# A state-space block with a mixture of experts on one core: the order of each body rewritten, the ranking of experts in two operations fewer

## The chip, the cores and the metric

One core of one Trainium2 chip runs the whole program. The time is the device time of one execution in microseconds (us); each version is run three times and the median is given. The engines are TensorE (PE; its weight loads are PEld), VectorE (DVE), ScalarE (ACT), GpSimd (POOL) and the DMA queue of SyncE (SP). Each runs its own list of instructions in order, and they wait for one another through semaphores.

## The reference

Sixteen sequences of 256 tokens with 256 features go through two residual layers, each followed by a layer norm. The parts that matter, in short:

```python
# layer 1, a selective scan
x = rmsnorm(resid) * norm_w
skip = x @ W_skip.T;  x = silu(causal_conv4(x @ W_in.T) + conv_b)      # 512 channels
delta = softplus(x @ W_d1.T @ W_d2.T + b_d2)
B, C = x @ W_Bm.T, x @ W_Cm.T                                         # 16 states
h_t = exp(delta_t * A) * h_{t-1} + (delta_t * x_t) * B_t;  y_t = sum_n h_t[n] * C_t[n]
out = resid + ((y + x * W_D) * silu(skip)) @ W_out.T;  x = layernorm(resid + out)
# layer 2, eight experts of which two count, and a shared one
probs = softmax(x @ gate_w.T); the two largest, divided by their sum, are `combine`
out = sum_e combine_e * ((silu(x @ w_gate_e) * (x @ w_up_e)) @ w_down_e) + sigmoid(..) * shared(x)
x = layernorm(x + out)
```

## The kernel before, in words

**Bodies and stages.** The work is a pipeline written out in full. `run(body)` makes a body for g = -2 to 17 on every engine. Body g runs up to five stages for different sequences: R (load and RMS statistics of g+2), P (projections, convolution, softplus for q = g+1), S (the scan of g), F (out projection, layer norm and start of the experts for f = g-1), T (the rest of the experts for e = g-2). So bodies -2 and -1 only fill the pipeline (the head), bodies 0 to 15 scan, and bodies 16 and 17 only empty it (the tail).

**What a body does.** The scan of one sequence is 32 steps, k = 0 to 31, each of two states of one block of 128 channels (512 elements a partition). For step k ACT writes the decays, `decay(k)` (L1201, two Exp into the PSUM tile dA[k % 2]); POOL forms the drive of two steps in one operation, `drive` (L1568, dbx, two buffers); DVE scans, `scan(k)` (L1810); then the states are multiplied by C, on POOL (`weigh`, L1578) or, where `on_vector(g, k)` says so, on DVE (`weigh`, L1822); and PE adds the product up in PSUM by four transposes (`sum_states`, three steps later, at L558). In the bodies with all five stages 6 of 32 products are DVE's and 26 POOL's. In body 0 16 are DVE's, in bodies 1 and 15 12.

**The order around the steps.** Everything else is hung between the steps. Each engine has lists `steady` and `special[g]` of entries (s, stage, work): at step s, ahead of its own operation of that step, the engine does the named work, in the order written. These lists are the order that the change rewrites. Their work, by names: `gate(f, i)` and `up(f, i)` on PE, ten of each for a sequence (six matmuls, L696), with `gate_sig` on ACT (L1240), `glu_gate` (L1742) and `glu_up` (L1754) on DVE; `hid_turn(n)` on PE (L558) and `copy_hT` on ACT (L1247); `down(n, 0 or 1)` on PE (L743); `d1`, `bc`, `d2` on PE (L617, L630, L642) with `copy_d1` and `copy_bc` on ACT; the softplus, which is `softplus_parts` (Abs and Relu, L1140 and L1141), `softplus_exp` (L1146), `softplus_one` (L1157) and `softplus_log` (L1150) on ACT, then `softplus_loss`, `softplus_positive`, `delta`, `delta_x` (L1642 to L1657) on DVE, and `copy_delta` (L1161) on ACT, which the next body's first decay waits for; `x1_turn`, `copy_x1T`, `split_x1` (L1672), after which router and gates of the next sequence may begin; `y_back` (PE) and `y_gate` (DVE, L1668); `skip` (PE, L604), `skip_sig`, `skip_silu` (L1663).

**PSUM.** Two banks, work[0] and work[1], are shared. The tables `USES` and `USES_AT[g]` list who holds which bank in which order, and `take` waits until the reader of the use before has finished.

**Ranking.** `route_top(n)` makes of the exponentials of a token's eight logits the rank of each expert: is another one greater (`gt`, L1718), is it equal (`eq`, L1719), times a lower triangle (L1723), added (L1725), summed (L1727); then the two of rank 0 and 1 are kept and scaled (L1729 to L1737). Each of the first four is 128 elements wide.

Of the kernel before, what the change touches and what calls it, by code (L numbers as in the profile page):

```python
# [56 lines left out]
def build(nc, resid, w_xin, norm_w, conv_w, conv_b, w_d1, w_d2, b_d2, w_bc, a_log, w_dd, w_out,  # L57
# [28 lines left out]
    LONG = 1e20  # L86
    assert TT == 2 and KD == 2 and J == 4 and FT == 14 and TAPS == 4 and R == P and NX == 8 and CH * 5 == FEAT

    def on_vector(g, k):

        if g.base == 0:
            return k % 2 == 1
# [27 lines left out]
    with ExitStack() as ctx:  # L120
# [28 lines left out]
        lower = sb("lower", [P, NX, NX])  # L149
# [58 lines left out]
        def part(a, *shape):  # L208
# [7 lines left out]
            if len(shape) == 3:  # L216
# [7 lines left out]
        eq = part(128, TT, NX, NX)  # L224
# [3 lines left out]
        w0_in = sem("w0_in")  # L228
        wx_in = sem("wx_in")
# [7 lines left out]
        prep_conv = sem("prep_conv")  # L237
        PREP = 3
# [23 lines left out]
        d2_read = sem("d2_read")  # L262
        sp_exp = sem("sp_exp")
# [32 lines left out]
        RT2 = 10  # L296
# [32 lines left out]
            ("d1", 0, "P", 1, d1_read, 1, 1),  # L329
            ("bc", 1, "P", 1, bc_read, 1, 1),  # L330
            ("yb0", 1, "S", 0, yg_done, J, 1),
            ("d2_0", 0, "P", 1, d2_read, 8, 4),
# [9 lines left out]
                ("in0", 1, "P", 1, xa_done, 2, 1),  # L342
                ("in1", 2, "P", 1, xa_done, 2, 2),
                ("skip0", 3, "P", 1, sk_done, 2, 1),
                ("bc", 0, "P", 1, bc_read, 1, 1),
                ("d1", 5, "P", 1, d1_read, 1, 1),
                ("sp0", 1, "P", 1, dlt_done, 2, 1),
                ("d2_0", 6, "P", 1, d2_read, 8, 4),
                ("sp1", 0, "P", 1, dlt_done, 2, 2),
# [7 lines left out]
                ("d1", 0, "P", 1, d1_read, 1, 1),  # L357
                ("d2_0", 0, "P", 1, d2_read, 8, 4),
                ("bc", 1, "P", 1, bc_read, 1, 1),
                ("yb0", 1, "S", 0, yg_done, J, 1),  # L360
# [5 lines left out]
            1: [  # L366
# [9 lines left out]
                ("d1", 0, "P", 1, d1_read, 1, 1),  # L376
                ("bc", 1, "P", 1, bc_read, 1, 1),
                ("yb0", 1, "S", 0, yg_done, J, 1),
                ("d2_0", 0, "P", 1, d2_read, 8, 4),
# [15 lines left out]
                ("d1", 0, "P", 1, d1_read, 1, 1),  # L395
                ("bc", 1, "P", 1, bc_read, 1, 1),
                ("yb0", 1, "S", 0, yg_done, J, 1),
                ("d2_0", 0, "P", 1, d2_read, 8, 4),
# [11 lines left out]
                ("yb0", 1, "S", 0, yg_done, J, 1),  # L410
                ("x1T", 0, "F", -1, x1T_low, 1, 1),
# [42 lines left out]
        def uses(n):  # L454

            return USES_AT.get(n, USES)

        def last_reader(name, g):

            body, order = g.base, uses(g.base)  # L460
            i = [u[0] for u in order].index(name)
# [1733 lines left out]
```

## Time and profile before

| what | us |
|---|---|
| median of three runs | 1262.1 (1259.26 to 1263.52) |
| the profiled execution | 1257.98 |
| its span, first to last instruction | 1256.2 |
| first scan starts | 41.64 |
| bodies 3 to 11, each | about 72.5 |
| last scan to the end | about 72.4 |

The profiled execution's time is its span and 1.8 us around it. The median of the runs is 4.1 us above it. The times of bodies are taken between the first scans of neighbouring bodies.

### The profile page before, as it was taken

Reading aid. Unit: us, or ns where it says so; the run is one execution under the profiler, and the core shown is the slowest. Engines: PE = TensorE matmul, PEld = TensorE weight load, DVE = VectorE, ACT = ScalarE, POOL = GpSimd, SP = SyncE. Lnnn points to the kernel's source line nnn. Section 1 sums busy time; section 2 is a strip of 40 time slices with the busy share of each in tenths; the row PEclk is TensorE's granted clock in tenths of the full one; section 3 lists DMA queues with packets and bytes.
Section 4 is the critical chain, followed back from the end, with each engine's and each line's share of the span. In section 5 each row is a group of like instructions: output and inputs, shape, how many; then the busy total and the mean of one; then the engine's idle time right before and its main releaser. Section 6 shows DMA issues by size and latency. Waiting matters only on the chain.

```text
span 1256.2 us, 21414 instructions
## 1 busy us (share of the span) xinstructions
PE 1165.0 (93%) x7104; PEld 1022.7 (81%) x7104; DVE 1141.6 (91%) x1979; ACT 1019.7 (81%) x2299; POOL 1104.8 (88%) x660
## 2 busy tenths in 40 slices
PE   6466699999999999999999999999999999999998
PEld 4355589898888989898898888889888988878897
DVE  2898999999999999999999999999999999999853
ACT  6787688989889898988889897888979788787542
POOL 5798979999999999999999999999999999989600
PEclk8677899999999999999999999999999999999999
DMA  7403040312204040220404022140402213040000
GB/s 270 145 22 130 1 140 5 123 40 70 91 11 152 1 140 22 93 69 26 136 2 152 10 94 68 32 130 3 150 10 94 68 45 108 9 144 1 18 9 9
DMA packets 37150, 89.31 MB, mean 71 GB/s; under 512 B 4432, under 2 KB 19248, under 8 KB 37040
## 3 DMA queue, kind: packets, MB, share of 16 engines
q1 hardware_dynamic: 36464, 87.88, 21.3%
q8 instruction: 56, 0.92, 0.3%
q14 instruction: 54, 0.44, 0.1%
q10 hardware_dynamic: 576, 0.08, 0.0%
HBM read 83.22 MB, written 4.72 MB: 70 GB/s over the span
## 4 chain that ended last, share of the span: by engine, by line
PE 40%; DVE 29%; ACT 10%; issue 10%; POOL 9%; DMA 1%; DVEq 0%; ACTq 0%; SPq 0%; POOLq 0%
DVE pr L1810 9%; PE yT L558 8%; PE ops L743 7%; PE ups L696 6%; PE gps L696 5%; POOL dbx L1568 5%; DVE dA L1810 5%; POOL pr L1578 4%; ACT dA L1201 3%; DVE hid L1754 3%; PE work L630 2%; DVE work L1628 2%; PE ups L558 2%; PE work L617 2%; PE ups L685 2%
## 5 line engine op out<-in xcount | busy, mean ns | idle before, releaser
L1568 POOL TENSOR_TENSOR dbx<-dx,Bb 128x1024 f32<-128x1024 f32 x256 | 612.0, 2391 | 14.4 <-DVE dx L1657 8.4
L1578 POOL TENSOR_TENSOR pr<-pr,Cb 128x512 f32<-128x512 f32 x394 | 501.3, 1291 | 52.5 <-DVE pr L1810 52.1
L1201 ACT ACTIVATE dA<-dlt,amat 128x256 f32<-128x256 f32 x1024 | 446.6, 474 | 87.1 <-DVE pr L1822 62.9
L1810 DVE TENSOR_TENSOR_SCAN pr<-dA,dbx 128x512 f32<-128x512 f32 x394 | 472.1, 1214 | 6.0 <-ACT dA L1201 4.4
L558 PE MATMUL yT<-idn,pr 128*128 128x128 f32 x2048 | 302.9, 279 | 13.6 <-POOL pr L1578 11.8
L558 PEld LDWEIGHTS yT<-idn,pr 128*128 128x128 f32 x2048 | 250.0, 144 | 47.4 <-POOL pr L1578 20.2
L743 PE MATMUL ops<-wdn,hT 128*128 128x256 f32 (+1 forms) x896 | 235.5, 381 | 0.0
L743 PEld LDWEIGHTS ops<-wdn,hT 128*128 128x128 f32 (+1 forms) x896 | 154.0, 190 | 11.5 <-ACT hT L1247 0.4
L1810 DVE TENSOR_TENSOR_SCAN dA<-dA,dbx 128x512 f32<-128x512 f32 x118 | 143.6, 1217 | 0.0
L696 PE MATMUL ups<-wuh,x1Th 128*128 128x352 f32 x300 | 111.8, 372 | 16.6 <-ACT hT L1247 7.1
L1754 DVE SCALAR_TENSOR_TENSOR hid<-ups,comb,hid 128x176 f32<-128x176 f32 (+1 forms) x270 | 102.0, 415 | 24.4 <-PE ups L696 22.7
L696 PE MATMUL gps<-wgh,x1Th 128*128 128x352 f32 x310 | 119.4, 385 | 2.0 <-DVE hid L1742 2.0
L1247 ACT ACTIVATE hT<-ups 128x384 f32<-128x384 f32 (+1 forms) x128 | 69.0, 539 | 43.5 <-PE ups L558 42.6
L696 PE MATMUL gps<-wgh,x1Tl 128*128 128x352 f32 x310 | 100.5, 324 | 0.0
L1240 ACT ACTIVATE hid<-gps 128x352 f32<-128x352 f32 x155 | 71.7, 462 | 35.3 <-PE gps L696 35.3
L696 PE MATMUL gps<-wgl,x1Th 128*128 128x352 f32 x310 | 100.2, 323 | 0.0
L696 PE MATMUL ups<-wuh,x1Tl 128*128 128x352 f32 x300 | 96.7, 322 | 0.0
L696 PE MATMUL ups<-wul,x1Th 128*128 128x352 f32 x300 | 96.5, 322 | 0.0
L1628 DVE SCALAR_TENSOR_TENSOR work<-xin,convw,work 128x256 f32<-128x256 f32 x186 | 80.5, 480 | 11.0 <-ACT work L1114 11.0
L696 PEld LDWEIGHTS ups<-wuh,x1Th 128*128 128x128 f32 x300 | 56.3, 188 | 40.0 <-ACT hT L1247 21.3
L1742 DVE SCALAR_TENSOR_TENSOR hid<-hid,gps 128x352 f32<-128x352 f32 x155 | 79.1, 510 | 9.9 <-ACT hid L1240 9.9
L1822 DVE TENSOR_TENSOR pr<-dA,Cb 128x512 f32<-128x512 f32 x118 | 81.1, 688 | 1.7
(165 smaller groups left out, 2036.4 us busy)
## 6 DMA issues: line engine op xcount, KB each, us to landing
Bb<-bc_scratch SPq DMA_DIRECT2D x64, 512.0 KB, 4.8
Cb<-bc_scratch SPq DMA_DIRECT2D x64, 512.0 KB, 3.9
xr<-resid_dram SPq DMA_DIRECT2D x16, 256.0 KB, 2.8
x<-resid_dram SPq DMA_DIRECT2D x16, 256.0 KB, 2.8
out_dram<-ob SPq DMA_DIRECT2D x16, 256.0 KB, 4.3
wdn<-w_down_dram SPq DMA_DIRECT2D x1, 1664.0 KB, 14.3
wxin<-w_xin_dram SPq DMA_DIRECT2D x2, 512.0 KB, 5.4
hid<-w_gate_dram SPq DMA_DIRECT2D x1, 880.0 KB, 7.9
```

What stands on the lines that cost most here:

```text
L558: return mm(dst, src, idn[:], start=start, stop=stop, is_transpose=True, skip_group_check=True)
L696: last = mm(dst, x[:, k, t * P:(t + 1) * P], w[:, k, a:a + CH], start=(k == 0 and n == 0), stop=(k == KD - 1 and n == 2), skip_group_check ...
L743: last = mm(ops[:, t, :], hT[0:rows_of(p), n % TRING, m, :], wdn[0:rows_of(p), p, :], start=(p == 0), stop=(p == FT - 1), skip_group_check ...
L1201: ins = af(dA[m][:, n, :], dlt[:, par, j, :], ACT.Exp, scale=amat[:, j, ns:ns + 1])
L1240: af(hid[:, a:a + CH], gate_bank(f, i)[:, 0:CH], ACT.Tanh, scale=0.5).then_inc(g_tanh, 1)
L1568: nc.gpsimd.tensor_tensor(dbx[:, c % DRING], dx[:, gpar, j, :].unsqueeze(1).broadcast_to([P, QUAD, L]), Bb[:, qd * QUAD:(qd + 1) * QUAD, : ...
L1578: nc.gpsimd.tensor_tensor(pr[:, k % PR], pr[:, k % PR], Cb[:, n:n + 2, :], ALU.mult)\
L1628: stt(w[:, h, :], xin[:, j, tap:tap + L], convw[:, j, tap:tap + 1], w[:, h, :], ALU.mult, ALU.add).then_inc(conv_step, 1)
L1742: stt(hid[:, a:a + CH], hid[:, a:a + CH], 1.0, gate_bank(f, i)[:, 0:CH], ALU.add, ALU.mult).then_inc(g_read, 1)
L1754: last = stt(seg, up_bank(f, i)[:, a:b], comb[:, t, x:x + 1], seg, ALU.mult, ALU.mult)
L1810: nc.vector.tensor_tensor_scan(states, decays, dbx[:, c % DRING, n:n + 2, :].rearrange("p n t -> p (n t)"), 0.0, mul, add)\
L1822: tt(pr[:, k % PR], dA[k % 2][:], Cb[:, n:n + 2, :], mul).then_inc(cmul_dve, 1)
```

## The change

The arithmetic stays, but for the ranking, which is made from differences, and the first softplus. The lists of all engines are rewritten for all bodies, with lists of their own for body 2, which used the steady ones. What is not order:

```diff
     def on_vector(g, k):
         if g.base == 0:
-            return k % 2 == 1
+            return k % 16 in (1, 3, 6, 9, 11, 13, 15)
...
         USES = [
...
-            ("d1", 0, "P", 1, d1_read, 1, 1),
-            ("bc", 1, "P", 1, bc_read, 1, 1),
-            ("yb0", 1, "S", 0, yg_done, J, 1),
-            ("d2_0", 0, "P", 1, d2_read, 8, 4),
+            ("d1", 1, "P", 1, d1_read, 1, 1),
+            ("bc", 0, "P", 1, bc_read, 1, 1),
+            ("d2_0", 1, "P", 1, d2_read, 8, 4),
+            ("yb0", 0, "S", 0, yg_done, J, 1),
             ("d2_1", 1, "P", 1, d2_read, 8, 8),
...
-            pe.wait_ge(w0_in, 16 * 4)
+            pe.wait_ge(id_in, 16)
...
# softplus_parts on ACT
+                    if g.base == -1:
+                        af(spz[:, j, :], w, ACT.Abs, bias=bd2[:, j:j + 1]).then_inc(d2_read, 2)
+                        return
...
# new on DVE, used in the head alone
+                def first_relu(i):
+                    dve.wait_ge(d2_read, 4 * i + 4)
+                    for h in range(2):
+                        j = 2 * i + h
+                        ts(dx[:, qar, j, :], halves(f"d2_{i}", q)[:, h, :], bd2[:, j:j + 1], 0.0,
+                           ALU.add, ALU.max).then_inc(relu_done, 1)
...
# route_top on DVE
-                        tt(gt[:], other, own, ALU.is_gt).then_inc(rt2, 1)
-                        tt(eq, other, own, ALU.is_equal).then_inc(rt2, 1)
+                        tt(diff, other, own, ALU.subtract).then_inc(rt2, 1)
                         return
...
-                        tt(eq, eq, lower[:].unsqueeze(1).broadcast_to([P, TT, NX, NX]), ALU.mult).then_inc(rt2, 1)
-                    elif n == 2:
-                        tt(gt[:], gt[:], eq, ALU.add).then_inc(rt2, 1)
+                        tt(gt[:], diff, least[:].unsqueeze(1).broadcast_to([P, TT, NX, NX]), ALU.is_ge).then_inc(rt2, 1)
...
+                def least_step():
+                    dve.wait_ge(wf_in, 16 * 5)
+                    ts(least[:], least[:], -TINY, TINY, ALU.mult, ALU.add).then_inc(prep_least, 1)
```

The steady lists, cut to what the text speaks of (DVE, then ACT, then PE; the first of each pair of minus and plus is before):

```diff
# DVE
-                    (20, "F", lambda: split_x1()),
-                    (25, "S", lambda: y_gate(g, par, 0)),
-                    (26, "S", lambda: weigh(25)),
-                    (28, "P", lambda: (softplus_loss(0), softplus_positive(0))),
-                    (28, "P", lambda: delta(0)),
-                    (28, "P", lambda: delta_x(0)),
-                    (31, "P", lambda: (softplus_loss(1), softplus_positive(1), delta(1), delta_x(1))),
+                    (18, "F", lambda: split_x1()),
+                    (26, "S", lambda: (weigh(25), y_gate(g, par, 0))),
+                    (27, "F", lambda: (glu_up(f, 0), glu_gate(f, 2))),
+                    (28, "F", lambda: glu_up(f, 1)),
+                    (29, "P", lambda: softplus_loss(0)),
+                    (30, "P", lambda: softplus_positive(0)),
+                    (30, "F", lambda: glu_up(f, 2)),
+                    (30, "S", lambda: y_gate(g, par, 1)),
+                    (30, "P", lambda: delta(0)),
+                    (31, "P", lambda: (softplus_loss(1), softplus_positive(1), delta_x(0), delta(1), delta_x(1))),
# ACT
-                    (28, "P", lambda: softplus_log(0)),
-                    (28, "F", lambda: copy_hT(f, 0)),
-                    (28, "P", lambda: softplus_log(1)),
-                    (31, "P", lambda: (softplus_one(1), copy_delta(0))),
+                    (30, "P", lambda: softplus_exp(1)),
+                    (30, "F", lambda: copy_hT(f, 0)),
+                    (31, "P", lambda: softplus_log(0)),
+                    (31, "T", lambda: ln2_norm(e, par, 0)),
+                    (31, "P", lambda: softplus_one(1)),
+                    (31, "F", lambda: copy_hT(f, 1)),
+                    (31, "P", lambda: softplus_log(1)),
+                    (32, "P", lambda: copy_delta(0)),
# PE
-                    (19, "F", lambda: x1_turn()),
-                    (23, "P", lambda: (d1(0), d1(1))),
-                    (24, "P", lambda: bc(0)),
-                    (25, "P", lambda: bc(1)),
-                    (25, "P", lambda: d2(0)),
-                    (27, "F", lambda: (gate(f, 2), up(f, 0))),
-                    (28, "F", lambda: up(f, 1)),
-                    (29, "F", lambda: hid_turn(f, 0)),
+                    (16, "T", lambda: (down(e, 4, 1), hid_turn(e, 6), down(e, 5, 0), up(e, 9))),
+                    (16, "P", lambda: in_proj(1, 0)),
+                    (16, "F", lambda: x1_turn()),
+                    (21, "P", lambda: d1(0)),
+                    (22, "P", lambda: (bc(0), d1(1))),
+                    (24, "P", lambda: d2(0)),
+                    (25, "P", lambda: bc(1)),
+                    (26, "F", lambda: gate(f, 2)),
+                    (27, "F", lambda: (up(f, 0), up(f, 1), gate(f, 3), hid_turn(f, 0))),
```

In the head (body -1) ACT's list puts `conv_sig(1)` ahead of `cast_last` (the cast of the last weight part, L1073), with `rms_sqrt` between the two `conv_sig`; `skip_sig(q, qar, 0)` comes after the logarithms and `skip_sig(.., 1)` goes to body 0, as do both `skip_silu`. PE does the skip products around the d1, bc and d2 products instead of ahead of them, all four of these at steps 29 and 30. In body 0 DVE does 14 products instead of 16, and `y_back(.., 1)` with `y_gate(.., 1)` goes on to body 1. In body 1 PE does one half of a skip product and `y_back(f, 1)` ahead of the last sum of the body before, where it did all four halves of the two skip products. Of the next sequence's experts body 15 does gates 0 to 3 and ups 0 to 2 (before: gates 0 to 4 and ups 0 to 3); body 16 does gate 0 (before: gates 0 to 2 and ups 0 and 1), and body 17 the rest.

## Rows read from the trace of the kernel before

**Rows 1.** First part of the page: busy time, share of the span, instructions.
```profile
span 1256.2 us, 21414 instructions
PE 1165.0 (93%) x7104; PEld 1022.7 (81%) x7104; DVE 1141.6 (91%) x1979; ACT 1019.7 (81%) x2299; POOL 1104.8 (88%) x660
```

**Rows 2.** Busy time by stretch (start:end, length): bodies 0, 1, 6, 15, tail.
```profile
core 0: us, PE busy (x) PEld busy (x) DVE busy (x) ACT busy (x) POOL busy (x), PEclk, DMA share, GB/s
41.64:105.82 64.18, 39.80 (x176) 30.49 (x177) 61.91 (x75) 51.54 (x114) 58.00 (x33) 0.69 0.23 74
105.82:179.06 73.24, 58.64 (x328) 49.57 (x327) 66.64 (x104) 54.68 (x128) 62.63 (x37) 0.89 0.19 66
469.29:541.85 72.56, 71.03 (x446) 62.81 (x445) 69.99 (x124) 62.67 (x144) 69.64 (x43) 1.00 0.22 70
1122.86:1183.80 60.94, 58.11 (x385) 53.02 (x384) 60.01 (x104) 45.84 (x104) 58.16 (x34) 1.00 0.06 19
1183.80:1250.00 66.20, 66.09 (x394) 60.88 (x392) 28.35 (x79) 24.56 (x47) 1.27 (x1) 1.00 0.03 9
```

**Rows 3.** Waits inside body 6 (469.29:541.85): DVE's, then POOL's longest.
```profile
DVE hid L1754 <- PE ups L696: 1.1, 3, 0.6
DVE sk L1668 <- PE work L558: 0.6, 1, 0.6
DVE hid L1742 <- ACT hid L1240: 0.3, 1, 0.3
...
POOL pr L1578 <- DVE pr L1810: 2.7, 1, 2.7
```

**Rows 4.** Timeline of DVE in body 6: the ranking, and the scan after it.
```profile
518.84 0.29 DVE L1718 TENSOR_TENSOR gt<-ups,exs 128x128 f32<-128x128 f32 x1
519.04 0.29 DVE L1719 TENSOR_TENSOR ups<-ups,exs 128x128 f32<-128x128 f32 x1
519.24 1.22 DVE L1810 TENSOR_TENSOR_SCAN pr<-dA,dbx 128x512 f32<-128x512 f32 x1
...
522.05 0.28 DVE L1725 TENSOR_TENSOR gt<-gt,ups 128x128 f32<-128x128 f32 x1
522.25 1.23 DVE L1810 TENSOR_TENSOR_SCAN dA<-dA,dbx 128x512 f32<-128x512 f32 x1
```

**Rows 5.** Timeline of DVE in body 6: products of the softplus between scans.
```profile
536.71 0.68 DVE L1642 SCALAR_TENSOR_TENSOR work<-work,spz 128x512 f32<-128x512 f32 x1
537.42 0.69 DVE L1647 TENSOR_TENSOR work<-dx,work 128x512 f32<-128x512 f32 x1
538.22 0.70 DVE L1653 TENSOR_TENSOR work<-xin,work 128x512 f32<-128x512 f32 x1
```

**Rows 6.** Timeline of ACT in body 6: the logarithms and their two table loads.
```profile
527.98 1.28 ACT L1150 ACT_TABLE_LOAD   x1
529.28 0.64 ACT L1150 ACTIVATE xin<-spz 128x512 f32<-128x512 f32 x1
529.95 0.60 ACT L1247 ACTIVATE hT<-ups 128x512 f32<-128x512 f32 x1
530.44 0.62 ACT L1150 ACTIVATE xin<-spz 128x512 f32<-128x512 f32 x1
531.09 1.28 ACT L1201 ACT_TABLE_LOAD   x1
532.38 0.87 ACT L1201 ACTIVATE dA<-dlt,amat 128x256 f32<-128x256 f32 x2
```

**Rows 7.** Timeline of the head, ACT and one row of DVE.
```profile
17.12 0.60 ACT L1119 ACTIVATE spz<-work 128x512 f32<-128x512 f32 x1 [0.98 <-DVE work L1628]
18.37 1.66 DVE L1628 SCALAR_TENSOR_TENSOR gps<-xin,convw,gps 128x256 f32<-128x256 f32 x4
20.67 1.67 ACT L1073 ACTIVATE wuh<-hT 128x1760 fp32r<-128x1760 f32 x1 [2.56 <-DMA hT<-w_up_dram]
22.25 0.58 ACT L1119 ACTIVATE spz<-gps 128x512 f32<-128x512 f32 x1
...
31.37 0.50 ACT L1141 ACTIVATE dx<-dA,bd 128x256 f32<-128x256 f32 x1
31.72 0.66 ACT L1146 ACTIVATE spz<-spz 128x512 f32<-128x512 f32 x1
...
40.17 0.60 ACT L1161 ACTIVATE dlt<-work 128x510 f32<-128x510 f32 x1 [0.65 <-DVE dx L1657]
```

**Rows 8.** Waits from 105.8 to 125 us, the start of body 1.
```profile
ACT yTs L1182 <- PE yT L558: 3.0, 1, 3.0
DVE pr L1810 <- ACT dA L1201: 2.6, 1, 2.6
```

**Rows 9.** Chain that ended last, where it has gone over to PE (start, length).
```profile
1170.07 1.13 DVE pr L1810
1171.74 1.22 PE gps L696 x6
1172.97 0.96 PE ups L696 x6
...
1179.52 0.86 PE ops L743 x4
```

More of the change, by code:

```diff
@@ L456, in uses, with last_reader @@
             return USES_AT.get(n, USES)
-        def last_reader(name, g):
+        def last_reader(name, g, gr):
             body, order = g.base, uses(g.base)
-            i = [u[0] for u in order].index(name)
+            i = [(u[0], body + u[3]) for u in order].index((name, gr.base))
             mine = order[i][1]
@@ L821, in body @@
+                    (30, "S", lambda: y_back(g, 1)),
+                    (30, "F", lambda: (up(f, 2), down(f, 0, 0))),
+                    (31, "F", lambda: (hid_turn(f, 1), down(f, 0, 1))),
                 ]
@@ new lines, in body @@
+                        (16, "P", lambda: in_proj(1, 0)),
+                        (16, "F", lambda: x1_turn()),
+                        (16, "P", lambda: in_proj(1, 1)),
+                        (16, "T", lambda: (down(e, 5, 1), down(e, 6, 0), hid_turn(e, 7), down(e, 6, 1))),
+                        (17, "F", lambda: gate(f, 0)),
+                        (17, "T", lambda: down(e, 7, 0)),
+                        (17, "F", lambda: router(0)),
+                        (17, "T", lambda: down(e, 7, 1)),
@@ new lines, in body @@
+                        (18, "T", lambda: (up(e, 9), down(e, 5, 1))),
+                        (18, "F", lambda: x1_turn()),
+                        (19, "T", lambda: down(e, 6, 0)),
+                        (20, "F", lambda: gate(f, 0)),
+                        (21, "T", lambda: (hid_turn(e, 7), down(e, 6, 1))),
+                        (22, "T", lambda: (down(e, 7, 0), down(e, 7, 1))),
+                        (23, "F", lambda: (router(0), router(1))),
+                        (24, "S", lambda: y_back(g, 0)),
@@ new lines, in body @@
+                        (21, "F", lambda: gate_sig(f, 0)),
+                        (22, "S", lambda: copy_yT(g, 1)),
+                        (22, "P", lambda: conv_sig(1)),
+                        (23, "S", lambda: weigh_direct(3)),
+                        (23, "F", lambda: route_exp()),
+                        (24, "R", lambda: normalise(r, 1)),
+                        (24, "F", lambda: gate_sig(f, 1)),
+                        (24, "P", lambda: copy_d1()),
+                        (25, "P", lambda: copy_bc()),
@@ new lines, in body @@
+                        (24, "F", lambda: (route_top(2), glu_gate(f, 1), route_top(3))),
+                        (25, "F", lambda: route_top(4)),
+                        (26, "F", lambda: route_top(5)),
+                        (26, "S", lambda: y_gate(g, par, 0)),
+                        (26, "F", lambda: route_top(6)),
+                        (27, "S", lambda: weigh(26)),
+                        (27, "F", lambda: glu_up(f, 0)),
+                        (28, "F", lambda: (glu_gate(f, 2), glu_up(f, 1))),
@@ new lines, in body @@
+                        (30, "P", lambda: softplus_loss(0)),
+                        (30, "S", lambda: y_gate(g, par, 1)),
+                        (30, "F", lambda: glu_up(f, 2)),
+                        (30, "P", lambda: softplus_positive(0)),
+                        (30, "S", lambda: weigh(29)),
+                        (30, "P", lambda: delta(0)),
+                        (31, "P", lambda: (softplus_loss(1), delta_x(0), softplus_positive(1), delta(1), delta_x(1))),
+                    ],
@@ L1938, in body @@
+                    2: [
+                        (0, "T", lambda: glu_gate(e, 3)),
+                        (2, "T", lambda: (glu_up(e, 3), glu_gate(e, 4))),
+                        (4, "T", lambda: glu_gate(e, 5)),
+                        (4, "S", lambda: (weigh(3), skip_silu(g, par, 0))),
+                        (5, "T", lambda: (glu_up(e, 4), glu_gate(e, 6))),
+                        (6, "S", lambda: skip_silu(g, par, 1)),
+                        (7, "F", lambda: y_gate(f, qar, 2)),
                         (8, "F", lambda: y_gate(f, qar, 3)),
+                        (8, "T", lambda: glu_up(e, 5)),
@@ new lines, in body @@
+                        (26, "T", lambda: ln2_recip(e, par)),
+                        (26, "S", lambda: (weigh(25), y_gate(g, par, 0))),
+                        (27, "F", lambda: (glu_up(f, 0), glu_gate(f, 2))),
+                        (28, "F", lambda: glu_up(f, 1)),
+                        (29, "T", lambda: ln2_shift(e, par)),
+                        (29, "P", lambda: softplus_loss(0)),
+                        (30, "P", lambda: softplus_positive(0)),
+                        (30, "F", lambda: glu_up(f, 2)),
```

1488 lines of the change are left out of this document (809 added, 679 removed).

## The prediction

> **What bounds the kernel now.** The page comes first: four engines are busy for 81 to 93% of the span, so no total names the bound [rows 1]. The table by stretch says more. In body 6, which stands for bodies 2 to 14 (ten of those 13 last 72.5 us, the others up to 0.3 more), DVE is busy for 69.99 of 72.56 us, POOL for 69.64 and PE for 71.03 [rows 2]. Three engines are within 4% of full, PE's figure flattered by matmuls that overlap. None can be waited on for long without the period growing. The view of waits then tells what the 2.57 us are in which DVE does nothing: 1.1 us in three waits for an `up` of PE, 0.6 us for the turned y of `y_back(0)`, 0.3 us for a `gate_sig`, the rest in pieces below the view's bound [rows 3]. POOL's one long wait, 2.7 us, is the other side of the same thing: the first half of the softplus stands on DVE between scans 27 and 28 in one lump, and meanwhile no scan feeds POOL. The reader is to see that DVE is the bound by a little, that 2.57 us a body is what better order can win from it, and that POOL stops any gain at about 69.64 plus its own shortest waits, some 70.0 us.
>
> The ends differ. The head, 41.64 us to the first scan, is a chain through ACT. Body 0 has DVE busy for 61.91 of 64.18 us; body 1 is loose, 66.64 of 73.24 [rows 2]. From 1171.7 us on the chain runs through PE alone, and from the last scan to 1250.0 PE is busy for 66.09 of 66.20 us [rows 2, 9]: no order can shorten the tail, it can only move PE's work into or out of it.
>
> **The ranking.** Of four operations 128 elements wide two go, in 15 bodies that matter (1 to 15). Their duration is 0.29 us, but what a body gains is the step from start to start: 519.04 to 519.24 and 522.05 to 522.25, 0.20 us each [rows 4]. So 0.40 us a body, as long as DVE is the bound. The differences now go to PSUM, `gt` went to SBUF; both kinds stand in rows 4 with the same 0.29 and 0.20, so I take nothing for it. `least_step` comes once. The Trainium skill, "VectorE: DVE Perf Modes", section "The DRAIN you can't avoid", says that the next DVE operation does not start until the pipe has emptied; by that the two would be worth 0.58 us a body. The rows show starts 0.20 us after a start that lasts 0.29, so they disagree with it and decide.
>
> **The steady order.** I walked the new lists of DVE, PE and ACT once from scan 0 of a body, with steps from start to start out of the trace: scan 1.13 us [rows 9], a half softplus product 0.6, or 0.7 to 0.8 where it needs the one before [rows 5], six matmuls of a gate or up 0.96, four of a down or projection 0.86 [rows 9]. With no wait at all DVE comes round in 69.4 to 69.6 us, which is 69.99 less the ranking. Where does it meet a late partner? I find five places: `glu_gate(5)` 0.1 us, `y_gate(2)` 0.3 (wanted at 12.1, PE has turned it at 12.4), `res_sum_up` 0.3 (22.2 against 22.5), `glu_up(8)` 0.3, and `split_x1`, which moves up to step 18. That one in full: PE has summed step 12 at 30.5 us, then come down 0.86, turn 0.33, down 0.86, up 0.96, half of `in_proj(1)` 0.86 and `x1_turn` 0.45, so 34.9, and ACT's copy makes 35.8, while DVE is there at 35.1: 0.7 us. Sum 1.7 us where there were 2.57. The waits that rows 3 name are mostly gone: `y_gate(0)` now stands behind `weigh(25)`, and both first ups have a `glu_gate` or a scan between. The softplus is spread over steps 29 to 31, so POOL's 2.7 us goes too. What d1 and bc in banks of their own do is to let `d2(0)` and `d2(1)` follow d1 in one bank while y waits in the other; `d2(1)` no longer waits for `y_gate(0)` but for ACT's reading of `d2(0)`, which ACT does three steps earlier. I price that at nothing: ACT's 10 us of idle time in a body [rows 2] cover it. If they don't, `d2(1)` is late and with it the second half of the softplus, which is the rival below.
>
> So a steady body gains 0.4 + 0.9 = 1.3 us, from 72.5 to about 71.3; 13 bodies give 16.9 us. The bounds: no wait left but POOL's, 70.0 us, is 2.5 us a body; the waits only changed places, 0.4 us.
>
> **The head.** `conv_sig(1)` started at 22.25 because ACT stood behind the cast, which waited for its DMA until 20.67; its input was ready at 18.37 + 1.66 = 20.0. Now the square root comes ahead of it instead: 17.6, two table loads of 1.3 and the root 0.3 make 20.5. Gain 1.7 us [rows 7]. Four Relus leave ACT's chain, each 31.72 - 31.37 = 0.35: 1.4 us; DVE, idle there, makes them. The wait of 0.65 us in front of the second `copy_delta` goes with `skip_silu(0)`, and a `normalise` of 0.5 us comes in. Sum 3.3, with an earlier first matmul (only the identity is waited for) 3.5 us; bounds 2 and 5. **Body 0** gets two `skip_silu` (0.6 each) and loses two products (0.6 each) and a `y_gate` (0.35); with the earlier projections some of its 2.3 us of waits go: 0.8 us gained (0 to 2). POOL's two more products, 2.5 us, fit in its 6.2 idle us. **Body 1** loses a clear wait: ACT sat 3.0 us at `copy_yT` until PE, which had four halves of skip products to do first, had summed the last product, and DVE sat 2.6 us behind ACT [rows 8]. Now PE does one half and a turn there. With 0.4 for the ranking and 0.35 more for the moved `y_gate` I take 2.6 us (0 to 5).
>
> **The tail.** One gate and one up move out of body 15, 1.9 us more of PE in a stretch where PE is full. Body 15 itself loses 0.4 (ranking) and 0.4 (`glu_gate(3)`) on DVE, its bound (60.01 of 60.94). Net 1.1 us lost. And fewer gates of the last sequence are done ahead, so in body 17 `gate(3)` wants `glu_gate(2)`, which wants the ranking's end and a tanh behind a square root's table load; I put 0.7 us for that (0 to 4). Loss 1.8 us (gain 1 to loss 5).
>
> **Sum.** 3.5 + 0.8 + 2.6 + 16.9 - 1.8 = 22.0 us less. The profiled 1257.98 us (span 1256.2) becomes about 1236, and the median of the runs, 4.1 us above it, 1262.1 - 22 = 1240 us.
>
> **Rivals.** *The waits only change places.* PE is busy for 71.03 of 72.56 us, and of five meetings that I found all are with PE; if its real floor is higher than my blocks make it, DVE gets its inputs no sooner whatever the order. Against it: PE itself waits for DVE in rows 3's body, at the comb and at h. Then 13 x 0.4 = 5.2 in place of 16.9: 10.3 us less, 1252. *Nearly no wait is left:* 13 x 2.5 = 32.5, 37.6 us less, 1224.5.
>
> *The late logarithms, slower.* ACT's logarithms now stand between decay 30 and decay 31 with both table loads: 1.30, ln 0.52, norm 0.5, one 0.52, copy 0.49, ln 0.65, load 1.29, decay 0.8 [rows 6], 6.1 us in which no decay comes out. DVE covers it with a product 0.6, an up 0.62, `y_gate` 0.35, `delta(0)` 0.7, scan 30 1.13 and five products 3.5, 6.9 us [rows 5, 9]. The spare is 0.8 us: it decides whether ACT has decay 30 done less than 0.8 us after DVE comes to step 30. Before, the logarithms were earlier and decay 28 sat behind them, with 6 us of DVE's work as cover. Each us beyond costs 13 us. If it costs 2 us a body net of the 0.4, and the waits elsewhere stay, it is 13 x 1.6 = 20.8 more, less 5.1 at the other places: about 16 slower, 1278; break-even is at 0.8 us a body. For it: the cover is thin in every steady body. Against it: ACT is the least loaded engine, 62.67 of 72.56 us. The Trainium skill, "ScalarE: Activation LUTs", section "What ACT_TABLE_LOAD costs", puts a drain of 1380 ns behind each load of 1283 ns. By that the block would be 8.8 us and this rival would come true, at about 1280. The rows have the next activation 1.30 and 1.29 us after a load's start, so no such drain shows, and this chance stays small.
>
> **Chances.** As forecast 0.47 (its own range 1230 to 1250), nearly no wait 0.10, changed places 0.20, gains at the ends and in the middle eaten so that it is within 0.3% 0.09, late ACT 0.14. A difference of 0.3%, 3.8 us, is about what a measurement of this kernel can tell from none. Faster 0.77, same 0.09, slower 0.14. The range goes from the wait-free case, 1224, to just inside no change, 1262, and leaves out some 0.05 below and 0.15 above.
>
> **What would show it.** In the profile after: two operations fewer at the ranking in each body and DVE's busy time near 69.6; the period near 71.3; no wait of POOL above 1 us around scan 28; a wait at `split_x1` and at `res_sum_up`; the first scan near 38 us; no 2.6 us hole at scan 3 of body 1; PE solid in the tail, which is 2 us longer. A wait of scan 31 or of the next scan 0 for dA would be the late logarithms. I am wrong if the period is above 72.1 or the first scan later than 40.

## The result, and the profile after

The changed kernel takes 1226.05 us (median of four runs, 1224.41 to 1227.37) against 1261.8 (1259.26 to 1263.52) for the kernel before on the same chip: a ratio of 0.9734, 95% interval 0.9716 to 0.9752, 35.75 us less. The prediction was 1240 with a range from 1224 to 1262: the right sign, inside the range, and 14 us too small a gain. The profiled execution took 1224.41, its span is 1222.6.

Cut at the first scan of each body, the two profiles differ as follows (us; sums of the lengths between scan starts, the last piece from the end of the last scan to the span's end).

| stretch | before | after | change | forecast |
|---|---|---|---|---|
| to the first scan | 41.64 | 37.41 | -4.23 | -3.5 |
| body 0 | 64.19 | 64.50 | +0.31 | -0.8 |
| body 1 | 73.24 | 67.44 | -5.80 | -2.6 |
| bodies 2 to 14 | 943.80 | 919.86 | -23.94 | -16.9 |
| body 15 | 62.11 | 60.92 | -1.19 | with the tail |
| tail | 71.22 | 72.49 | +1.27 | +1.8 for both |
| span | 1256.19 | 1222.62 | -33.57 | -22.0 |

Over two thirds of what was gained lies in the steady bodies, whose period went from 72.5 to 70.76 us, 1.8 less where I had 1.3.

The page's busy times of the changed kernel, against [rows 1]:

```profile
PE 1141.8 (93%) x7104; PEld 1019.2 (83%) x7104; DVE 1126.2 (92%) x1950; ACT 1021.9 (84%) x2295; POOL 1107.0 (91%) x662
```

Busy time by stretch: bodies 0, 1, 6, 15 and the tail, against [rows 2].

```profile
core 0: us, PE busy (x) PEld busy (x) DVE busy (x) ACT busy (x) POOL busy (x), PEclk, DMA share, GB/s
37.41:101.91 64.50, 34.50 (x170) 27.09 (x171) 61.90 (x75) 50.05 (x111) 60.47 (x35) 0.74 0.26 90
101.91:169.35 67.44, 56.82 (x335) 47.16 (x334) 64.30 (x104) 55.88 (x129) 62.40 (x37) 0.92 0.21 72
452.56:523.32 70.76, 69.81 (x447) 62.94 (x445) 68.99 (x121) 62.97 (x144) 69.62 (x43) 1.00 0.23 72
1089.21:1150.13 60.92, 59.55 (x385) 54.43 (x384) 60.28 (x101) 45.87 (x104) 58.87 (x35) 0.97 0.08 23
1150.13:1216.00 65.87, 65.87 (x393) 61.20 (x392) 27.41 (x77) 24.14 (x46) 0.25 (x1) 1.00 0.02 5
```

The reader is to see something in body 6 that a busy time should not do. PE has the same matmuls in both kernels (447 and 446 in the two windows), and its busy time fell from 71.03 to 69.81. DVE lost two operations that are worth 0.40 us from start to start, and its busy time fell by 1.00. POOL's did not move (69.64 and 69.62), so the 1.8 us of the period are, for POOL, idle time that went: 2.92 us before, 1.14 after. A busy time holds more than work: an operation that starts a little late lengthens the union with the one before it, and waits too short for the view of waits stay inside. So neither 69.99 nor 71.03 was a floor.

DVE's waits in body 6, against [rows 3] (what waited, for what: us in sum, times, the longest):

```profile
DVE hid L1898 <- PE ups L720: 0.7, 1, 0.7
DVE sk L1813 <- PE work L582: 0.3, 1, 0.3
DVE dA L1959 <- ACT dA L1286: 0.2, 1, 0.2
DVE x L1825 <- PE work L687: 0.2, 1, 0.2
```

Four waits, 1.4 us in sum. `res_sum_up` is the one of my five meetings that came (0.2, forecast 0.3). `glu_gate(5)`, `y_gate(2)`, `glu_up(8)` and `split_x1` meet nobody. The longest, 0.7 us at `glu_up(0)`, I had not seen.

The chain of waits says why. First, in body 6 of the changed kernel, where it goes over to DVE (start, length, what), then the same place of the kernel before.

```profile
506.75 0.86 PE work L666 x4
507.62 0.99 PE ups L720 x6
...
508.69 0.14 DVE hid L1898
...
522.40 2.36 POOL dbx L1703
```

```profile
524.86 0.16 DVE comb L1737
...
525.06 1.24 PE ups L696 x6
...
526.71 0.40 DVE hid L1754
...
527.16 1.24 PE ups L696 x6
...
528.49 0.72 DVE hid L1754 x2
...
529.26 0.67 PE ups L558 x4
529.95 0.60 ACT hT L1247
530.55 0.52 ACT xin L1150
```

After, the chain of body 6 is PE's alone, block behind block, from the start of the body to 508.6, and goes over to DVE once, at `glu_up(0)`; DVE keeps it to the end. Before, it changed engines again and again: DVE's `comb`, PE's `up(0)`, DVE, PE's `up(1)`, DVE, PE's turn, ACT's `copy_hT`, and only behind that the logarithm.

Body 6 does not stand for all bodies here. The next one, equally long, has another chain:

```profile
522.40 2.36 POOL dbx L1703
...
557.23 2.34 POOL dbx L1703
...
559.59 1.22 DVE pr L1959
...
564.56 1.22 PE gps L720 x6
...
579.47 0.14 DVE hid L1898
...
580.23 1.22 PE ups L720 x6
```

Of bodies 3 to 13, six (4, 5, 7, 9, 10, 13) have POOL on the chain from the start to 36 us into the body, and five PE. From 41 to 56 us it is PE in all eleven, then DVE's `glu_up(0)`, and from 57 us on DVE in six and PE in five. Since the eleven bodies are equally long to 0.05 us, these chains are near ties, and the view follows now one and now another. Over the run PE has 58% of the chain where it had 40, POOL 18 where it had 9, and DVE 13 where it had 29. I had called DVE the bound by a little. After the change PE and POOL are level in the first half of a body, PE leads up to `glu_up(0)`, and PE and DVE are level behind it. POOL's waits in body 6 of the changed kernel, against the one of 2.7 us in [rows 3], are all that it still idles:

```profile
POOL dbx L1703 <- DVE dx L1802: 0.6, 1, 0.6
POOL pr L1713 <- DVE pr L1959: 0.3, 1, 0.3
POOL dbx L1703 <- DVE dA L1959: 0.3, 2, 0.2
```

In body 7 as in body 6 it works from 0.9 us ahead of the first scan to 65.0 us behind it without a wait.

### The profile page after: what moved, and what is told of

Read it like the earlier page. It is cut to its first block, busy times and chain, and to the rows that moved or that the text cites. A ratio compares the mean times of both kernels' runs of the same rounds, so it can differ in the third digit from the quotient of the medians.

```text
span 1222.6 us, 21389 instructions
## 1 busy us (share of the span) xinstructions
PE 1141.8 (93%) x7104; PEld 1019.2 (83%) x7104; DVE 1126.2 (92%) x1950; ACT 1021.9 (84%) x2295; POOL 1107.0 (91%) x662
## 4 chain that ended last, share of the span: by engine, by line
PE 58%; POOL 18%; DVE 13%; issue 5%; ACT 4%; DMA 1%; DVEq 0%; ACTq 0%; POOLq 0%
PE yT L582 12%; POOL dbx L1703 11%; PE ops L767 9%; PE gps L720 8%; POOL pr L1713 8%; PE ups L720 7%; DVE pr L1959 4%; PE work L612 3%; PE work L687 3%; PE ups L582 2%; PE work L628 2%; PE work L654 2%; PE work L641 2%; PE work L666 2%; PE ups L709 2%
## 5 line engine op out<-in xcount | busy, mean ns | idle before, releaser
L767 PE MATMUL ops<-wdn,hT 128*128 128x256 f32 (+1 forms) x896 | 233.0, 380 | 0.0
L1959 DVE TENSOR_TENSOR_SCAN dA<-dA,dbx 128x512 f32<-128x512 f32 x116 | 140.8, 1214 | 5.0 <-ACT dA L1286 5.0
L720 PE MATMUL gps<-wgh,x1Th 128*128 128x352 f32 x310 | 115.0, 371 | 0.7
```

Source lines behind the costliest of these rows:

```text
L720: last = mm(dst, x[:, k, t * P:(t + 1) * P], w[:, k, a:a + CH], start=(k == 0 and n == 0), stop=(k == KD - 1 and n == 2), skip_group_check ...
L767: last = mm(ops[:, t, :], hT[0:rows_of(p), n % TRING, m, :], wdn[0:rows_of(p), p, :], start=(p == 0), stop=(p == FT - 1), skip_group_check ...
L1959: nc.vector.tensor_tensor_scan(states, decays, dbx[:, c % DRING, n:n + 2, :].rearrange("p n t -> p (n t)"), 0.0, mul, add)\
```

## The experiments

Periods are mean lengths of bodies 3 to 13 in the profile of each run (before 72.57, after 70.76); the runs that leave these bodies alone give 70.76 to 70.81. Within the profile of the changed kernel the eleven bodies lie between 70.73 and 70.78. Twelve kernels were run. All but the second start from the changed kernel. The theories named B were written from body 6, before the other bodies' chains were compared.

### The ranking as it was

```diff
-                        tt(diff, other, own, ALU.subtract)
+                        tt(gt[:], other, own, ALU.is_gt)
+                        tt(eq, other, own, ALU.is_equal)
...
-                        tt(gt[:], diff, least, ALU.is_ge)
+                        tt(eq, eq, least, ALU.mult)
+                        tt(gt[:], gt[:], eq, ALU.add)
```

`least_step` goes with it. 

> The changed kernel, with only the ranking as it was before: four operations 128 elements wide in place of two, in 15 bodies (1 to 15). Theory A, the prediction's: DVE bounds the steady body, so every step from start to start adds up; 0.40 us a body comes back, 6.0 us in all, 1232 in place of 1226, and the period rises from 70.76 to about 71.15. Theory B, from the chain of waits of the changed kernel: in body 6 the chain runs through PE alone from scan 0 to about 508.6 us (56 us), and only then through DVE; the ranking stands in the PE part, so DVE has slack there and little comes back: 0 to 2 us, period 70.8 to 70.9.

Measured: 1222.42 us (1221.47 to 1223.49), ratio 0.9699 (0.9686 to 0.9712); that is faster than the changed kernel (0.9716 to 0.9752). The period is 70.75 against 70.76. Theory B: two more operations in every steady body cost nothing, since they fill idle time (DVE is idle for 1.4 us, not 1.8). The waits of body 6 with four operations:

```profile
DVE hid L1899 <- PE ups L720: 0.7, 1, 0.7
DVE x L1825 <- PE work L687: 0.2, 1, 0.2
```

The 0.3 us at `y_gate(0)` and the 0.2 us for dA are what they filled. Bodies 0 and 1 together are 129.30 us in place of 131.94, which I had not expected (eight profiles that leave them alone give 130.85 to 133.56); the part on `least_step` below takes it up.

### The new ranking in the kernel before

The same edit the other way round, with `least_step` behind `split_last` in body 0. 

> The kernel before, with only the shorter ranking put in. Theory A (DVE bounds everywhere): 0.40 us a body less, 1256 in place of 1262, period from 72.5 to 72.1. Theory B (in the steady body DVE stands behind PE at the ups and gates after the ranking, since rows of before show it waiting 1.1 us for ups): the time is eaten by the next wait for PE, and less than 2 us is gained.

Measured: 1259.94 us (1258.0 to 1261.64), ratio 0.9995 (0.9986 to 1.0003). The period fell from 72.57 to 72.43, 0.15 us of the 0.40; the waits of DVE for an `up` grew from 1.1 to 1.8 us. There the ranking is on the chain, but PE is next behind it. The profile has bodies 0 and 1 longer by 5.4 us, which more than ate the 1.7 us of the 13 steady bodies. `least_step` is in them with 2.33 us; what the rest is stays open, since body 0 also differs by 2.5 us between profiles whose edits leave it alone (63.96 to 66.47).

### Where an engine has time to spare: four probes

```diff
+                        nc.vector.tensor_reduce(spare[:], idn[:].unsqueeze(1).broadcast_to([P, 4, P]), AX.X, ALU.add)\
+                            .then_inc(spare_done, 1)
...
-                    for k in range(KD):
+                    for k in (0, 1, 0, 1) if i == 0 and h and 2 <= g.base <= NG - 2 else (0, 1):
...
-                    for h in range(2):
+                    for h in (0, 1, 0, 1) if i and 2 <= g.base <= NG - 2 else (0, 1):
```

> The changed kernel with a probe: one more DVE operation (a sum over 512 elements a partition, about 0.6 us by the nearest rows of that width) just ahead of step 13 in bodies 2 to 14; its result is used by nothing. Theory A (DVE is the bound, each of its steps counts): period up by 0.55 to 0.6, 7 to 8 us more in 13 bodies. Theory B (from scan 0 to about 508.6 us of body 6 the chain is PE's alone, DVE has slack there): 0 to 0.2 us a body, 0 to 2.6 us in all. The run with the old ranking, whose period stayed at 70.74, speaks for B.

> The same probe of DVE, ahead of step 28 in bodies 2 to 14, where the chain of body 6 has gone over to DVE (from 508.6 us). Theories A and B alike: the whole 0.55 to 0.6 us a body, period 71.3, 7 to 8 us more. If it is hidden here too, neither holds, and the softplus's end waits for something else (ACT's logarithms, POOL).

> The changed kernel with a probe of PE: the four matmuls of in_proj(0, 1), step 9, are made twice in bodies 2 to 14 (0.86 us more of PE a body, same values). Theory A (DVE bounds): little, under 0.3 us a body, 4 us in all. Theory B (PE bounds from scan 0 to step 27): all of it, period 71.6, 11 us more.

> The same for the two matmuls of d2(1) at step 27, bodies 2 to 14 (0.43 us more a body), just ahead of up(f, 0), with which PE hands over to DVE. Theory A: near nothing. Theory B: period up by 0.43, 5.6 us more. PE's work behind that point (the ups, turns and downs of steps 27 to 31) is not on the chain of body 6.

The probe of DVE takes 0.57 us from start to start. I had the last probe of PE at half its size: two matmuls of this kind are four instructions, 0.86 us, as for `in_proj`.

| probe | size | period | more | median of two runs |
|---|---|---|---|---|
| DVE, step 13 | 0.57 | 71.10 | 0.34 | 1229.35 |
| DVE, step 28 | 0.57 | 71.38 | 0.62 | 1234.04 |
| PE, step 9 | 0.86 | 71.42 | 0.66 | 1234.29 |
| PE, step 27 | 0.86 | 71.62 | 0.86 | 1236.94 |

At step 27 and 28, PE and DVE both pay in full. In the middle neither does: PE pays 0.66 of 0.86 at step 9, DVE 0.34 of 0.57 at step 13, so each has 0.2 us to spare there. Theory B had none for PE and more for DVE; theory A is refuted by PE's 0.66. The ranking, at steps 23 to 26, where PE holds the chain in all eleven bodies, had 0.4 to spare. POOL was not probed. It holds the chain of six bodies just where PE and DVE have their 0.2 us, so it is the likely third engine of the first half; that is argued from the chains, not shown by a run.

### `comb` one scan later

```diff
-                    (26, "F", lambda: route_top(6)),
...
-                    (27, "F", lambda: (glu_up(f, 0), glu_gate(f, 2))),
+                    (27, "F", lambda: (route_top(6), glu_up(f, 0), glu_gate(f, 2))),
```

> The changed kernel, with one operation pair moved by one scan: route_top(6), which writes comb, stands behind scan 26, not ahead of it, in bodies 2 to 13. In body 6 comb is ready at 505.4 us and PE begins up(f, 0) at 507.3, so the ranking has 1.9 us to spare there; in the kernel before comb came at 525.0 and up(f, 0) started at 525.1, no spare. Moved, comb comes at about 508.0. Theory B (PE's chain reaches up(f, 0) and hands over to DVE there): up(f, 0) starts 0.7 us late, and all of it is lost, 0.6 to 0.8 us a body, 7 to 10 us more. Theory A (DVE is the bound and only reorders its work): near 0, since DVE does the same operations.

Measured: 1234.77 us (1234.37 to 1236.26), ratio 0.9799 (0.9784 to 0.9813). The period is 71.58, 0.82 more in twelve bodies, 9.9 us, with the same operations on every engine. PE's waits in body 6 of it:

```profile
PE ups L720 <- DVE hid L1898: 0.9, 1, 0.9
PE ups L720 <- DVE comb L1881: 0.6, 1, 0.6
```

Theory B again. It puts back what the chain of the kernel before shows above: there `comb` ends at 525.02 and `up(0)` starts at 525.06. In the changed kernel `comb` ends 1.88 us before PE comes, in each of bodies 3 to 13; in this run and in the kernel before it ends 0.05 us before, in each of them. So of all the handovers this one is the best shown: 0.82 us a body.

### The banks of d1 and B/C as they were

```diff
-            ("d1", 1, "P", 1, d1_read, 1, 1),
-            ("bc", 0, "P", 1, bc_read, 1, 1),
-            ("d2_0", 1, "P", 1, d2_read, 8, 4),
-            ("yb0", 0, "S", 0, yg_done, J, 1),
+            ("d1", 0, "P", 1, d1_read, 1, 1),
+            ("bc", 1, "P", 1, bc_read, 1, 1),
+            ("d2_0", 0, "P", 1, d2_read, 8, 4),
+            ("yb0", 1, "S", 0, yg_done, J, 1),
```

> The changed kernel, with the PSUM banks of d1 and the B/C products, of the first d2 half and of y_back(0) put back as they were (d1 and the first d2 in one bank, B/C, y_back(0) and the second d2 in the other); in body 1 bc(0) stands behind router(1), since it must now wait for the convolution's second half. The prediction priced this at nothing. Theory E: nothing, within 2 us of 1226. Rival F: d2(1) now waits for y_gate(0), which DVE makes only behind weigh(25), and is late by 0.5 us or more with the softplus behind it: 6 us more or above, period over 71.2, with a wait of PE at d2 and of ACT at the softplus parts.

Measured: 1235.48 us (1233.72 to 1236.86), ratio 0.9802 (0.9788 to 0.9816), 9 us more. The period is 71.09, 0.33 more, so 4.3 us in 13 bodies; the rest is in body 1 (70.29 in place of 67.44), where `bc(0)` was moved as well, and in body 0 (66.87, at a lower granted clock; two runs that leave body 0 alone have 66.2 and 66.5 there). The mechanism is rival F's, at a smaller price. The chain of that run where it touches:

```profile
512.09 0.23 PE work L584 x2
...
512.35 0.44 DVE sk L1815
...
512.83 1.13 PE work L668 x4
513.96 0.97 PE ups L722 x6
```

`y_back(0)`, then `y_gate(0)`, and only then `d2(1)`, which starts 0.69 us behind the start of PE's last sum (512.14 and 512.83). In the changed kernel `d2(1)` follows at once, 0.44 us behind it.

### The softplus as it was

```diff
-                    (29, "P", lambda: softplus_loss(0)),
-                    (30, "P", lambda: softplus_positive(0)),
...
+                    (28, "P", lambda: (softplus_loss(0), softplus_positive(0), delta(0), delta_x(0))),
...
-                    (31, "P", lambda: softplus_log(0)),
-                    (31, "P", lambda: softplus_log(1)),
+                    (28, "P", lambda: (softplus_log(0), softplus_log(1))),
```

The first version had `copy_hT` between and behind the logarithms, as before. 

> The changed kernel, with only the second half of the softplus of bodies 2 to 13 put back as it was: on DVE the four operations of the first half in one lump after scan 27 and the second half alone before scan 31; on ACT the two logarithms ahead of decay 28 to 30, not behind decay 30. Theory C: a good part of the steady gain comes from this, because each lump operation needs the one before (0.7 to 0.8 us a step against 0.6) and because POOL gets no scan for 2.7 us: period up by 0.8 to 1.2 us, 12 bodies, so 10 to 14 us more, 1236 to 1240, and POOL's long wait is back. Rival D: the softplus is worth 0.5 us at most in the first place (two to four products of 0.1 us each) and POOL's wait is caught up: 0 to 5 us more, period 70.8 to 71.2. The late logarithms as a loss (a rival of the prediction) would show here as a gain, under 1224.

It took 1338.73 us (1335.38 to 1340.21), ratio 1.0619 (1.0601 to 1.0636), 9.5 us more a body: ACT stood 5.6 us at `copy_hT(f, 1)` for a turn that PE makes only in step 31 now, and DVE stood behind ACT. That tells nothing of the softplus. The second version left `copy_hT` in place. 

> The run that put the softplus back as it was, mended: copy_hT(f, 0) and copy_hT(f, 1) stay where the changed kernel has them, in steps 30 and 31, so that ACT does not stand at a turn that PE makes only later (there 5.6 us). Bodies 2 to 13. Theory C: DVE's tail of the body is at full price (the probe at step 28 cost 0.62 us for 0.57), so the 0.5 us by which the lump's four operations are longer counts whole, and POOL's wait comes back: 0.5 to 1.0 us a body, 6 to 12 us more. Rival D: the logarithms ahead of decay 28 to 30 make up for it: within 2 us of 1226.

Measured: 1280.60 us (1277.31 to 1282.68), ratio 1.0158 (1.0140 to 1.0176). Most bodies last 75.05 us, 4.3 more: both theories missed it. The waits of DVE in body 7, and the chain across ACT:

```profile
DVE hid L1874 <- ACT hid L1325: 3.0, 2, 2.0
```

```profile
608.06 0.35 ACT hid L1325
...
608.43 1.28 ACT L1235
...
610.90 1.28 ACT L1286
...
613.42 1.75 PE yT L582 x14
```

All of the softplus's first part now stands on ACT ahead of `gate_sig(f, 2)`, which DVE's new order wants at step 27, and both table loads ahead of `copy_yT`, for which PE waits. The chain goes through ACT for nine microseconds. So it isn't the lump of DVE's that costs (four operations at 0.1 us each), but ACT's place in the new order: with `glu_gate(2)` before scan 27, what ACT does ahead of `gate_sig(2)` is waited for. In the kernel before, DVE wanted `gate_sig(2)` only behind the lump. These two orders could not be mixed in either of the ways tried, and what the move of the logarithms would be worth alone stays open.

### `least_step` on another engine

```diff
-                        (22, "S", lambda: halve_wout()),
+                        (22, "S", lambda: (halve_wout(), least_step())),
...
-                        (8, "S", lambda: (split_last(), least_step())),
+                        (8, "S", lambda: split_last()),
```

> The changed kernel, with the one-off least_step moved off DVE: ACT makes it (one activation of 128x64) behind halve_wout in body 0. Reason: on DVE this operation, 64 elements wide, took 1.25 us between 52.37 and 53.62, and 2.33 us in the run of the old order with the new ranking; both times it ended with a POOL operation (53.57 and 57.48), and body 0 was 62.35 us without it against 64.50 with it. Theory: the hold of POOL's operation costs 1.2 us and a chain behind it some more; 1.2 to 2.2 us less, 1224 to 1225, body 0 near 62.4, the period unchanged at 70.76. Rival: body 0's length there was the granted clock or chance, and nothing changes.

Measured: 1225.54 us (1224.46 to 1226.22), ratio 0.9722 (0.9708 to 0.9737): no difference from the changed kernel that its interval can tell. Bodies 0 and 1 are 129.95 us, 0.9 below the lowest of the eight profiles that leave them alone, but the first scan came at 38.59 against 37.41 and body 2 was 0.3 longer. So a gain of 1 to 2 us shows in the stretch and not in the time. What keeps the old ranking 3.6 us ahead over whole runs I can say only in part: 2.6 us of its profile is in bodies 0 and 1. The old ranking in the new order is the fastest version measured here.

### Two edits at the start

```diff
                         (1, "S", lambda: skip(g, 0, 0)),
+                        (1, "S", lambda: skip(g, 0, 1)),
                         (2, "F", lambda: y_back(f, 1)),
-                        (3, "S", lambda: skip(g, 0, 1)),
-                        (4, "S", lambda: skip(g, 1, 0)),
-                        (5, "S", lambda: skip(g, 1, 1)),
+                        (2, "S", lambda: (skip(g, 1, 0), skip(g, 1, 1))),
...
-                        (23, "P", lambda: first_relu(0)),
```

> Two edits of the changed kernel in stretches of their own, read by stretch. First, in the head, the four Relus are ACT's again, not DVE's: the prediction's 1.4 us; first scan about 1.4 us later at the same granted clock (37.4 us at 0.92 over 22 to 30 us, 38.7 at 0.78, 39.5 to 40.1 at 0.60 to 0.66). Rival: ACT waited for PE between them anyway, and it is 0.4 us or less. Second, in body 1, the skip halves of PE stand as before: two of them ahead of y_back(f, 1), and both of the second ahead of the sum of step 32; the y_gate goes one scan up with it. Theory: the hole at scan 3, 2.6 us before and 2.0 in the changed kernel, grows back by 1 to 2 us and body 1 is 68.5 to 69.5 us long (67.44 with the change). Rival: DVE's other waits take it up, body 1 unchanged.

1231.53 us (1229.19 to 1232.50), ratio 0.9764 (0.9748 to 0.9781). Body 1 is 70.36 us: 2.9 to 3.5 more than in the runs that left it alone (66.9 to 67.4). The hole at DVE's scan 2 is 4.2 us:

```profile
109.54 0.42 DVE L1807 TENSOR_TENSOR sk<-work,sk 128x256 f32<-128x256 f32 x1 [0.41 <-PE work L582]
114.13 1.23 DVE L1953 TENSOR_TENSOR_SCAN dA<-dA,dbx 128x512 f32<-128x512 f32 x1 [4.17 <-ACT dA L1282]
```

So the three halves of a skip product that PE makes ahead of the last sum are paid for whole (3 x 0.86 us of PE are 2.6). The first scan came at 40.52 with a granted clock of 0.66 between 22 and 30 us, against 39.46 at 0.66 in the run with the probe of PE at step 9: the Relus are worth about 1.0 us, not 1.4.

## Why the prediction was right, and what it mis-sized

**The bound.** "DVE is the bound by a little" was wrong in which engine, right in how little. I read it from busy times. The chain of waits was at hand [rows 9] and I used it only in the tail; in body 6 it shows the changes of engine that the new order does away with. The warning that POOL stops any gain at about 70.0 us was the better half of that paragraph: the period came to 70.76, with 1.14 us of POOL idle.

**The ranking, 0.40 us a body.** This step failed. The 0.20 us from start to start is right, the worth is nothing: 70.75 with four operations, 70.76 with two. In the order of before, where it stood on the chain, it was worth 0.15. In all, the changed kernel is 3.6 us slower with the shorter ranking and its `least_step` than with the old one.

**The waits, 0.9 us a body.** DVE's idle time went from 2.57 to 1.77, 0.8, as forecast, though not at the places that I named (the blocks that I added up for `split_x1` make 34.8, not 34.9, which changes nothing). What I left out is in the other part of the period, DVE's busy time: it fell by 1.0, of which the ranking is 0.4. The rest, 0.6, is operations that start sooner behind the one before (with four operations, as many as before, it is 69.35: 0.64 less). Counted from start to start, idle time included, the 32 scans of body 6 took 38.5 us and take 37.4, and the eight softplus products 5.7 and take 5.2. A scan steps at 1.12 us where the next operation has its inputs, and at 1.2 to 1.4 where that one's come just in time, and such a piece stands in no row of waits. And the 0.4 of the ranking is no gain of its own either, as the run with four operations shows: the period is 70.76 with or without it. Measured by that, the whole 1.8 us a body (23.9 in 13, where I had 16.9) came from the order, a term I had at 0.9. Two pieces of it are shown by runs: `comb` ahead of PE by 1.88 us (0.82) and the banks (0.33). That leaves 0.66 us, if the two add up, for the rest of the order, the spread softplus among it; it was not taken apart. That the period came to within 0.54 us of my 71.3 is partly luck: 0.4 too much for the ranking stood against 0.9 too little for the order.

**The banks, nothing.** This step failed too: 0.33 us a body. I had put the relation in the right words (`d2(1)` no longer waits for `y_gate(0)`), then priced it by ACT's idle time, though it is PE that waits.

**The late logarithms.** The rival didn't come true. The rows show my block to the tenth:

```profile
513.76 1.28 ACT L1235 ACT_TABLE_LOAD   x1
515.05 0.63 ACT L1235 ACTIVATE xin<-spz 128x512 f32<-128x512 f32 x1
...
517.90 1.28 ACT L1286 ACT_TABLE_LOAD   x1
519.20 0.88 ACT L1286 ACTIVATE dA<-dlt,amat 128x256 f32<-128x256 f32 x2
```

From 513.76 to 520.08 no decay comes out, 6.3 us (forecast 6.1). DVE comes to scan 31 at 521.03, 0.9 us behind that (forecast 0.8), and does not wait. The next activation starts 1.29 to 1.30 us after the start of each load, which itself lasts 1.28, so this case shows no drain behind a load of the 1380 ns that the Trainium skill ("ScalarE: Activation LUTs", section "What ACT_TABLE_LOAD costs") gives.

**The head, 3.5 us.** The size came out (4.2), the step did not. `conv_sig(1)` starts at 21.88, not 20.5: the squares waited for their DMA until 17.12.

```profile
17.12 0.42 ACT L1164 ACTIVATE sqd<-xr 128x256 f32<-128x256 f32 x1 [1.36 <-DMA xr<-resid_dram]
...
20.59 1.28 ACT L1201 ACT_TABLE_LOAD   x1
21.88 0.60 ACT L1201 ACTIVATE spz<-gps 128x512 f32<-128x512 f32 x1
```

And most of the 4.2 us goes with TensorE's clock. The granted clock from 22 to 30 us was 0.53 in the profile of before and 0.92 in that of after. Runs whose heads are the changed kernel's have their first scan at 37.4 us (clock 0.92), 38.7 (0.78), 39.5 (0.66) and 40.1 (0.60); heads of before, 40.22 at 0.70 and 41.64 at 0.53. At like clock the new head is about 1 us shorter, as much as the Relus alone are worth. Whether it also raises the clock (0.90 or more in 6 of the 11 profiles with that head, in none of two with the old) is open.

**Body 0, 0.8 us gained.** It lost 0.3: `least_step`, which I had named and never priced, took 1.25 us there. But body 0 differs by more than that between profiles that leave it alone (63.96 to 66.47), so 0.3 us is no finding.

**Body 1, 2.6 us.** It gave 5.8. The hole that I counted on is still 2.0 us of 2.6, so the step as I put it gave 0.6; but with the halves of the skip products where they were it would be 4.2. The rest came as in the steady bodies: DVE's other waits went from 4.0 to 1.1 us, and its busy time from 66.64 to 64.30.

**The tail, 1.8 us lost.** With body 15 it came to 0.1. The gate and up that moved cost 1.3 in the tail, body 15 gave 1.2 back, and the 0.7 us for late gates did not come: PE was busy for all of the 65.87 us.

**What would show it.** The period "near 71.3" was 70.76, DVE's busy time 68.99, not 69.6; no wait of POOL above 0.6 us in body 6 (right); a wait at `res_sum_up` (right), none at `split_x1` (wrong); the hole of body 1 shrank to 2.0 us and did not go (wrong); first scan near 38 (37.4); PE solid in the tail (right).

## What to carry to other kernels

Before pricing operations that go, put them on the chain of waits: the same pair was worth 0.15 us in one order and nothing in another, while one operation moved by a scan cost 0.8. Where several engines are above 90%, busy time isn't a floor, and the engine whose busy time stays the same (here POOL) tells by its idle time what there was to gain and what is left; look at the chain of several bodies, since near ties make it differ from one to the next; compare steps from start to start of the same kind of operation in tight and in loose places, since that is where a better order wins what no row of waits shows. And compare heads only at the same granted clock.

## What the runs showed of the hardware

A DVE operation of 64 elements took 1.25 us, and 2.33 in the second run. The rows of DVE and POOL in the changed kernel, then in the kernel before with the new ranking:

```profile
50.33 2.12 DVE L1943 TENSOR_TENSOR wul<-hT,wuh 128x1760 fp32r<-128x1760 f32 x1
52.37 1.25 DVE L1938 TENSOR_SCALAR least<-least 128x64 f32<-128x64 f32 x1
...
50.56 3.01 POOL L1713 TENSOR_TENSOR pr<-pr,Cb 128x512 f32<-128x512 f32 x1
```

```profile
55.20 2.33 DVE L1795 TENSOR_SCALAR lower<-lower 128x64 f32<-128x64 f32 x1
...
53.39 4.09 POOL L1570 TENSOR_TENSOR dbx<-dx,Bb 128x1024 f32<-128x1024 f32 x1
```

Both times DVE's small operation ends within 0.05 us of POOL's operation (53.57 and 57.48), and that one is itself 1.7 us longer than its kind (1.26 and 2.36), near the 1.9 us that DVE's long subtraction still had to run when it started. Each seems to have held the other off to its end; no run was made of this alone. But the run with the old ranking has no `least_step`: there POOL's product beside the same subtraction takes 3.03 us (from 50.54), and the scan that DVE starts at 52.37, beside it, takes its usual 1.21. So the subtraction holds POOL without `least_step`, and POOL held `least_step` but not the scan. The Trainium skill, "SBUF — State Buffer", section "Who interferes with whom", says that a DVE operation in a 2-port mode, which `tensor_scalar` can enter, and a GpSimd operation keep each other out for a whole instruction, and that a DVE operation with two inputs in SBUF contends with a GpSimd operation that reads SBUF. These rows agree with it, as far as `least_step` did run in such a mode, which no row tells. DVE's products of dA and C (0.68 us) and its scans are no test of it: they read dA in PSUM, so they have one input in SBUF, and they run beside POOL's work in every body with no such stall.
